# The last column of each scan goes to the carry buffer by a transfer instead of a ScalarE copy, with other slot counts for states and products

## The edit

The copy of a state's four last columns moves from ScalarE to a DMA of the sync engine, which waits for the four scans and then moves 128 x 4 single numbers from h to carry. There is one semaphore for each state number modulo 4. The ring of h grows from 8 to 12 slots of 512 columns, the ring of ch shrinks from 6 to 4 pairs. A scan that starts a state now waits for the save of the state three before it (two before it, earlier), whose slots it takes.

```diff
-RH = 8
-RC = 6
+RH = 12
+RC = 4
+RK = 4
...
+def is_saved(n):
+    return (n // NST) % PERB != PERB - 1
...
 def saved(n):
-    return sum(1 for m in range(n + 1) if (m // NST) % PERB != PERB - 1)
+    return sum(1 for m in range(n % RK, n + 1, RK) if is_saved(m))
...
-        carry_done = sem("carry_done")
+        carry_done = [sem(f"carry_done_{s}") for s in range(RK)]
...
+            def save_carry(n):                                   # sync engine
+                if is_saved(n):
+                    sp.wait_ge(scans, DG * (n + 1))
+                    first = DG * n % RH
+                    with nc.allow_non_contiguous_dma(reason="one number per scan"):
+                        sp.dma_start(carry[:, n % NST, :], h[:, first:first + DG, SEC - 1]).then_inc(carry_done[n % RK], 16)
...
+                    save_carry(NST * c + 2 * j)
+                    save_carry(NST * c + 2 * j + 1)
                     if 8 * c + RB + j < ALL // 8:
                         load_c(8 * c + RB + j)
...
-            def save_carry(n):                                   # ScalarE
-                if (n // NST) % PERB != PERB - 1:
-                    act.wait_ge(scans, DG * (n + 1))
-                    first = DG * n % RH
-                    act.activation(carry[:, n % NST, :], h[:, first:first + DG, SEC - 1], ACT.Copy)\
-                        .then_inc(carry_done, 1)
...
-                    if n and k % DG == 2:
-                        save_carry(n - 1)
...
-                if g == 0 and n >= 2:
-                    least(dve, carry_done, SAVED[n - 2])
+                if g == 0 and n >= RH // DG:
+                    least(dve, carry_done[(n - RH // DG) % RK], 16 * SAVED[n - RH // DG])
```

## What the kernel has to compute

```python
xc = silu(conv1d(in_proj(norm(x))) + conv_b)
delta = softplus(xp[..., :1] * dt_w + dt_b)     # xp = x_proj(xc): dt, 16 B's, 16 C's
dA = exp(delta[..., None] * A)
dB = delta[..., None] * Bp[:, :, None, :] * x[..., None]
def step(h, inp):
    dA_t, dB_t, C_t = inp
    h = dA_t * h + dB_t
    return (h, einsum('bdn,bn->bd', h, C_t))
_, ys = lax.scan(step, h0, (dA, dB, C))
...
x = layernorm(x + ssm_layer(x))
x = layernorm(x + expert_layer(x))              # 8 experts, top 2, 640 slots each
```

## Where the time went without the edit

| what | value |
|---|---|
| median of 3 runs | 1294.79 us (1292.49 to 1294.8) |
| profiled execution, its own time | 1296.53 us |
| its span in the profile | 1294.8 us, 20372 instructions |
| busy share of the span | TensorE 91%, VectorE 68%, ScalarE 72%, GpSimd 67% |
| chain that ended last, share of the span | TensorE 59%, ScalarE 19%, VectorE 8%, GpSimd 7%, issue 5%, DMA 2% |

### One profiled run, no edit

The page is one execution under the profiler, slowest core; times in us unless marked ns, Lnnn a source line. Parts: engine busy times, 40 slices in busy tenths (PEclk is TensorE's granted clock), DMA queues, the critical chain, the costliest instruction groups (busy, mean ns, idle before and its releaser), DMA issues.

```text
span 1294.8 us, 20372 instructions
## 1 busy us (share of the span) xinstructions
PE 1173.3 (91%) x7486; PEld 1008.2 (78%) x7486; DVE 874.7 (68%) x1252; ACT 936.8 (72%) x1599; POOL 865.1 (67%) x561
## 2 busy tenths in 40 slices
PE   8898898899979889997998999898879999999995
PEld 6777797788769778976987897788668777777774
DVE  4697888879888988987898888898861111111125
ACT  4899999999899989989898988998921111111115
POOL 1497877877897798889779978998953221211245
PEclk9998999899989999999999999898989999999998
DMA  3144120121212122111211201133302322333345
GB/s 87 51 125 131 40 76 33 43 88 44 65 43 91 41 67 82 50 51 43 82 39 67 69 33 37 48 115 111 111 25 82 69 54 85 94 102 102 93 123 199
DMA packets 62082, 96.89 MB, mean 75 GB/s; under 512 B 9591, under 2 KB 47628, under 8 KB 61854
## 3 DMA queue, kind: packets, MB, share of 16 engines
q1 hardware_dynamic: 51406, 79.13, 18.7%
q0 software_dynamic: 10032, 15.13, 5.2%
q10 hardware_dynamic: 544, 1.31, 0.3%
HBM read 73.47 MB, written 27.65 MB: 78 GB/s over the span
## 4 chain that ended last, share of the span: by engine, by line
PE 59%; ACT 19%; DVE 8%; POOL 7%; issue 5%; DMA 2%; POOLq 0%; DVEq 0%; ACTq 0%; SPq 0%
PE banks L1423 11%; PE banks L1412 11%; PE banks L1094 10%; PE banks L1105 8%; DVE h L1438 6%; ACT decay L780 6%; ACT uT L797 5%; PE banks L1138 5%; POOL ch L632 3%; PE banks L1208 3%; PE banks L1152 2%; PE banks L1117 2%; PE banks L1162 2%; POOL slot_rows L661 2%; PE banks L1184 2%
## 5 line engine op out<-in xcount | busy, mean ns | idle before, releaser
L632 POOL TENSOR_TENSOR ch<-h,c_bc 128x1024 f32<-128x1024 f32 x255 | 601.8, 2374 | 111.2 <-DVE h L1438 95.6
L1438 DVE TENSOR_TENSOR_SCAN h<-decay,carry,banks 128x512 f32<-128x512 f32 x384 | 474.3, 1265 | 73.0 <-PE banks L1094 47.8
L1094 PE MATMUL banks<-ident,uT 128*128 128x128 f32 x2048 | 330.4, 286 | 75.2 <-DVE h L1438 31.0
L780 ACT ACTIVATE decay<-delta,nega 128x512 f32<-128x512 f32 x512 | 359.6, 713 | 31.2 <-DVE h L1438 28.8
L1094 PEld LDWEIGHTS banks<-ident,uT 128*128 128x128 f32 x2048 | 249.3, 146 | 137.2 <-DVE h L1438 68.0
L1105 PE MATMUL banks<-ident,ch 128*128 128x128 f32 x2048 | 315.3, 281 | 1.7 <-POOL ch L632 1.6
L1105 PEld LDWEIGHTS banks<-ident,ch 128*128 128x128 f32 x2048 | 250.6, 146 | 2.4 <-POOL ch L632 2.4
L1066 ACT ACTIVATE hid<-banks,b_sb 128x640 f32<-128x640 f32 x64 | 50.8, 794 | 221.0 <-PE banks L1412 221.0
L726 POOL DMA_INDIRECT y_rows<-eo_w,gidx x35 | 54.3, 1550 | 202.2 <-DVE eo_w L1730 196.9
L1438 DVE TENSOR_TENSOR_SCAN h<-decay,banks 128x512 f32<-128x512 f32 x128 | 150.7, 1208 | 35.7 <-PE banks L1094 31.1
L797 ACT ACTIVATE uT<-dxT_odd,bcT 128x512 f32<-128x512 f32 x232 | 158.5, 710 | 0.0
(11 more groups left out here) (183 smaller groups left out, 1528.4 us busy)
## 6 DMA issues: line engine op xcount, KB each, us to landing
c_bc<-c_rows SPq DMA_DIRECT2D x64, 512.0 KB, 3.7
w_even<-in_w_dram SPq DMA_DIRECT2D x8, 1024.0 KB, 6.9
w_odd<-in_w_dram SPq DMA_DIRECT2D x8, 1024.0 KB, 7.5
slot_rows<-rows POOLq DMA_DIRECT2D x1, 5160.0 KB, 25.9
xg<-slot_rows SPq DMA_DIRECT2D x7, 645.0 KB, 4.3
x_in<-in_x_dram SPq DMA_DIRECT2D x8, 512.0 KB, 6.4
xb<-in_x_dram SPq DMA_DIRECT2D x8, 512.0 KB, 7.3
y_rows<-rows SPq DMA_DIRECT2D x8, 512.0 KB, 6.4
```

Of the source, the lines that this page charges most:

```text
L632: pool.tensor_tensor(ch[:, j % RC, :, :], h[:, k % RH:k % RH + 2, :], c_bc[:, q % RB, n % 2:n % 2 + 1, :].to_broadcast([P, 2, SEC]), ALU.m ...
L780: act.activation(decay[:, k % RD, :], delta[:, c % 2, g, :], ACT.Exp, scale=nega[:, n % NST, g:g + 1]).then_inc(decay_done, 1)
L1094: mm = pe.transpose(u_ps[k % 2][:, tcol(i)], uT[:, n % 2, i, g * P:(g + 1) * P], ident[:, :])
L1438: dve.tensor_tensor_scan(h[:, k % RH, :], decay[:, k % RD, :], u_ps[k % 2], start, ALU.mult, ALU.add).then_inc(scans, 1)
```

## Timing with the edit

About level: a run takes 0.18% less time than it did.

| | kernel before | changed kernel |
|---|---|---|
| median of 20 runs | 1295.22 us | 1292.8 us |
| ratio, 95% interval | 1 | 0.9982 (0.9976 to 0.9988) |
| gain by the ratio | | 2.3 us (1.6 to 3.1) |
| span of the profiled execution | 1294.8 us | 1293.4 us |

The change made the kernel 2.3 us faster; 5.3 us were forecast.

What follows compares the result with a forecast made beforehand. The prediction took the scan stage, about 50 to 950 us, as bound by no single engine, with TensorE 59% and ScalarE 19% of the chain. 1294.8 less 5 us, the rings cancelling, gave about 1289.5 us, range 1280 to 1298.

Steps and rivals of the forecast that it cites:

- 18.5 us x 27%: Scan stage: ScalarE time removed, times the part of the stage in which ScalarE ends last; about 5 us gained.
- the size of the removal: ScalarE in six of eight sections: 96 copies of 193 ns go, 18.5 us, about 3.1 us of each section.
- The share of 27%: Scan stage, 900 us: ScalarE ends last in about 27%, if all its 19% of the chain, 246 us, lies there.
- The landing should not be waited for: Saves of state: transfers land in 4.4 or 2.4 us, before the scan reusing the slots, eight scans or 10.1 us later.
- the 10.1 us of eight scans: State slots: eight scans of 1,265 ns lie between the scan ending a state and the scan reusing its slots.
- about cancel: Rings: twelve state slots remove at most 3.5 us of wait; four product pairs cost well under 1 us per section.
- the 3.5 us of waits for ch: State ring: twelve slots remove a wait of at most 3.5 us.
- The prediction's way to a slower kernel: Queue shared with dt's row: transfers hold it up 2 us in each of seven sections, 1309 us; slower at all 0.14.
- The load of c_bc: Sync engine: this load lands in 3.7 us and has a pair of states, over 10 us, in hand.

## Review

### Why the prediction was wrong

The prediction had the direction and the mechanism: ScalarE's copies are on the path that ends the stage part of the time, and a transfer can take their place. It forecast 5.3 us, of which its own sum, 18.5 us x 27%, gives 5.0; the change brought 2.3 us (1.6 to 3.1).

- **The step that failed is the size of the removal.** The prediction put down 96 copies at the 193 ns of their records, 18.5 us. A copy held ScalarE for about 0.10 us: in the timeline of the kernel before, the next instruction starts 0.10 us after the copy does, while the copy's record still runs. ScalarE's busy time fell by 8.2 us, 85 ns per copy. With three further copies put beside each one, the busy time rose by 25.4 us for 288 copies, 88 ns each, and the kernel took 12.3 us longer. The removal was thus 96 x 0.10 = 9.6 us, and 27% of that, the prediction's share for ScalarE, is 2.6 us, which the measured interval holds.
- The Trainium skill, page "ScalarE: Activation LUTs", section "What ACT_TABLE_LOAD costs", says that ACTIVATE instructions back to back overlap by about 93 ns. This trace agrees: 193 ns of record, 0.10 us from start to start.
- **The main cause of the outcome** is this small relief: 9.6 us of ScalarE's time were removed and not 18.5, and only about a quarter of them ended last. With the saves left out altogether, neither copies nor transfers, the kernel was 2.1 us faster than before (0.6 to 3.6), no more than with the transfers. So it was not that 5 us were won and then given back by the transfers.
- **The share of 27% was a guess that came out near.** The prediction took it from ScalarE's 19% of the chain and the assumption that all of this lies in the scans. By the ratio, 2.3 of 9.6 us, 24%, came back on removal. The same profile allows a closer reading: the chain of the kernel before has 20 of the 96 copies in it, 2.5 us in sum, which is what the change brought. When copies were added, 12.3 of 28.8 us showed up, 43%, but only 27% stands in the chain as added copies, and the mean granted clock of TensorE was lower in those runs (0.960 against 0.965); whether the share changed is open.
- **"The landing should not be waited for" held, but only by the rings and in part by luck.** The prediction priced a transfer by loads of the same shape, 4.4 and 2.4 us, and the median was 2.0 us. It did not ask what else the DMA engines carry: one transfer in section 0 came 3.6 us behind the 5,160 KB that clear slot_rows, and took 16 us, more than the 10.1 us of eight scans that the prediction had in hand. With 8 state slots a scan waited 9.0 us for it, 4.8 us of the section were lost, and the transfers without the new rings gained nothing (ratio 1.0001, 0.9988 to 1.0014). With the clear cut in five, that wait was gone and the transfers with the old rings were 2.2 us faster than before (0.6 to 3.8). With 12 slots the transfer landed 0.2 us before the scan that takes its slots began, and that scan began 4.6 us after the one before it ended, as it does in the kernel before without any transfer; this pause was not in the prediction.
- **That the changes of the rings "about cancel"** was right in its sum: with the copies kept, the new rings gave a ratio of 1.0001 (0.9988 to 1.0013). It was wrong in its terms: the 3.5 us of waits for ch that the larger ring should remove are still there after the change. What the larger ring does is to give the slow transfer time to land.
- **The prediction's way to a slower kernel**, a row of dt held up by the transfers, did not come: ScalarE's waits for that row sum to 0.7 us after and 0.9 before. The load of c_bc, which was said to have over 10 us in hand, took 16.1 us behind the same clear and was late once, by 4.1 us. GpSimd stood idle there for 4.1 us in the kernel before too, and between two fixed points of the plan, ScalarE's loads of the silu tables in sections 0 and 1, the changed kernel took 109.7 us and the kernel before 109.6, so nothing was lost by it there.

### What to carry to other kernels

The time that a short instruction holds an engine is the distance from its start to the next start, where no wait lies between, not the length of its record; here that was half of it. What its removal can give is read from the chain of waits by adding up the pieces of that very instruction, here 2.5 us, rather than from the engine's share of the chain. When work moves from an engine to a queue, ask for the slowest transfer and not the median: look for large transfers in the same stretch, and give the buffer a ring that outlasts them.

### What the runs showed of the hardware

- A transfer of 512 single numbers of 4 bytes within SBUF took 0.594 us of the sync engine to issue and landed in 2.0 us at the median; 96 of them, about 50,000 packets, cost the kernel nothing that could be measured where the ring had 12 slots.
- Behind one transfer of 5,160 KB that GpSimd had issued, the same small transfer took 16 us, though it came from another queue. With that transfer cut into five of 1,032 KB, the small ones issued in the same stretch, between 80 and 130 us, landed in at most 3.8 us.
